# A two-layer attention and expert block: value products in two halves, other load and copy order

## The diff under test

Five things are moved; no arithmetic changes. The second `values` call of a unit goes behind the unit's last `scores_b` piece. The copy of the transposed queries (`qB_copy`) goes from VectorE to ScalarE, between the exponentials 1 and 2 of a unit; the copy of the value results (`o_copy`) goes from ahead of exponential 3 to behind it. The four loads of the first expert weights start as soon as the context has landed, ahead of all DMA transposes, and those of the second start behind all transposes. GpSimd cuts three groups of queries and keys ahead of the units in place of two. The products with the two gates, which stood together at unit 10, go to three places: ahead of the units, and in units 8 and 9.

```diff
+            sp.wait_ge(ld_c1, 16)
+            for n in range(PIECES):
+                load_piece(n)
             sp.wait_ge(pads_ready, 2)
             sp.wait_ge(qpads_ready, 1)
             for group in range(1, GROUPS):
                 transpose_group(group)
-                if group >= 3:
-                    load_piece(group - 3)
-            for n in range(GROUPS - 3, 2 * PIECES):
+            for n in range(PIECES, 2 * PIECES):
                 load_piece(n)
...
-            def fold_gates():
+            def fold_norm():
 
                 pool.wait_ge(ld_row, 16)
                 pool.wait_ge(tanh_ready, 1)
-                pool.wait_ge(ld_x, 16)
-                pool.wait_ge(t0_read, reads_up_to(T0_ORDER, ("bvo", 0)))
                 pool.tensor_scalar(gam2[:, :], gamma, tg[:, 1:2], None, ALU.mult).then_inc(folded, 1)
                 pool.tensor_scalar(bet2[:, :], beta, tg[:, 1:2], None, ALU.mult).then_inc(folded, 1)
+
+            def fold_bias():
+
+                pool.wait_ge(t0_read, reads_up_to(T0_ORDER, ("bvo", 0)))
                 link(pool.tensor_tensor(tbo[:, :], bo, bvo[:, :], ALU.add))
                 link(pool.tensor_scalar(tbo[:, :], tbo[:, :], tg[:, 0:1], None, ALU.mult))
+
+            def gated_input():
+
+                pool.wait_ge(ld_x, 16)
                 pool.tensor_tensor(xg[:, :, :], xs[:, :, :], tbo[:, :].unsqueeze(1).broadcast_to([P, B * QT, D]),
                                    ALU.add).then_inc(folded, 1)
...
-            for group in range(1, 3):
+            fold_norm()
+            for group in range(1, 4):
                 for keys in (False, True):
                     cut_half(group, keys)
             for i in range(UNITS):
-                if i == 10:
-                    fold_gates()
...
-                if i // 2 + 3 < GROUPS:
-                    cut_half(i // 2 + 3, i % 2 == 1)
+                if i // 2 + 4 < GROUPS:
+                    cut_half(i // 2 + 4, i % 2 == 1)
+                if i == 8:
+                    fold_bias()
+                if i == 9:
+                    gated_input()
...
+            def qB_copy(i):
+
+                act.wait_ge(t0_filled, uses_up_to(T0_ORDER, ("max", i)))
+                if i >= RING:
+                    act.wait_ge(b_filled, CH * (i - RING + 1))
+                act_copy(qB[:, i % RING, :], T0b[:, 0:S]).then_inc(t0_read, 1)
...
             for i in range(UNITS):
                 exps(i, 0)
                 if EARLY.get(i) == ("attnT", 0):
                     attnT_copy(0)
                 exps(i, 1)
+                if i + 1 < UNITS:
+                    qB_copy(i + 1)
                 exps(i, 2)
                 if i == 0:
                     v_copy(1)
+                exps(i, 3)
                 if i % 4 == 1 and 5 <= i < UNITS - 2:
                     o_copy(("O", (i - 5) // 4))
                 if i == UNITS - 1:
                     o_copy(("Oq", 6))
-                exps(i, 3)
...
-                if i + 1 < UNITS:
-                    qB_copy(i + 1)
...
                 if q >= 0:
                     values(q, r)
-                    values(q, r + 1)
                 if i + 1 < UNITS:
                     max_stack(i + 1)
                 scores_b(i, 2)
                 if i + LEAD < UNITS:
                     scores_a(i + LEAD, 1)
                 scores_b(i, 3)
+                if q >= 0:
+                    values(q, r + 1)
```

More of the change, by code:

```diff
@@ L516, in _ @@
             act.wait_ge(t0_read, reads_up_to(T0_ORDER, ("bvo", 0)))
-            act.wait_ge(t0_filled, uses_up_to(T0_ORDER, ("max", 0)))
-            act_copy(qB[:, 0, :], T0b[:, 0:S]).then_inc(t0_read, 1)
+            qB_copy(0)
             for i in range(UNITS):
@@ L665, in max_low @@
                                         ALU.subtract).then_inc(m_ready, 1)
[L667 to L672, removed]
             def o_view(name):
```

## The computation

```python
def reference(x, ctx, g_xattn, g_ffn, ...):          # x (2,256,128), ctx (2,512,128)
    q = split_heads(layernorm(x) @ Wq.T + bq)        # 16 heads of 8
    k, v = split_heads(ctx @ Wk.T + bk), split_heads(ctx @ Wv.T + bv)
    attn = softmax(q @ k.T / sqrt(8)) @ v
    x = x + tanh(g_xattn) * (merge(attn) @ Wo.T + bo)
    y = layernorm(x)
    rw = softmax(y.mean(axis=1) @ Wr + br)           # one choice of 2 of 8 experts per batch
    moe = sum over the top 2 e: share_e * (gelu(y @ W1[e] + b1[e]) @ W2[e] + b2[e])
    return x + tanh(g_ffn) * (layernorm(moe + y) * gamma + beta)
```

## The kernel as it stood

| what | before |
|---|---|
| median of three runs | 98.71 us |
| the profiled execution: its own time, its span | 97.16 us, 95.1 us |
| TensorE matmuls busy | 76.7 us (81%) |
| VectorE busy | 67.4 us (71%) |
| ScalarE busy | 56.4 us (59%) |
| GpSimd busy | 44.1 us (46%) |
| the 64 exponentials, L451 | 35.5 us, ScalarE idle before them 16.2 us |
| the 15 copies to qB on VectorE, L672 | 4.3 us |
| granted TensorE clock, mean | 0.992 |

### Its profile

The page is one execution under the profiler, slowest core; times in us unless marked ns, Lnnn a source line. Parts: engine busy times, 40 slices in busy tenths (PEclk is TensorE's granted clock), DMA queues, the critical chain, the costliest instruction groups (busy, mean ns, idle before and its releaser), DMA issues.

```text
span 95.1 us, 2083 instructions
## 1 busy us (share of the span) xinstructions
PE 76.7 (81%) x697; PEld 43.5 (46%) x697; DVE 67.4 (71%) x164; ACT 56.4 (59%) x116; POOL 44.1 (46%) x116
## 2 busy tenths in 40 slices
PE   5939479967987785989768879779999998999930
PEld 1239254623433332534323435333443596989930
DVE  3287669997898886899875848994475175366781
ACT  3204455496577668566964739668678675289400
POOL 6571886015754765365648963144521014440440
PEclk9999999999999999999999999999999999999996
DMA  1860037500338589498198589700000000000011
GB/s 53 298 241 0 0 78 143 110 0 0 62 60 193 136 63 236 110 197 176 22 134 239 98 190 386 315 12 0 0 0 0 0 7 0 0 3 3 0 55 55
DMA packets 13802, 8.74 MB, mean 92 GB/s; under 512 B 11616, under 2 KB 12128, under 8 KB 13792
## 3 DMA queue, kind: packets, MB, share of 16 engines
q1 hardware_dynamic: 13504, 8.02, 36.8%
q10 hardware_dynamic: 288, 0.60, 1.7%
HBM read 5.60 MB, written 0.26 MB: 62 GB/s over the span
## 4 chain that ended last, share of the span: by engine, by line
PE 55%; DVE 10%; DMA 10%; POOL 9%; ACT 7%; issue 6%; POOLq 1%; SPq 0%; DVEq 0%; ACTq 0%
PE bankV L968 10%; PE bankB L956 9%; PE T L887 7%; PE pairA L931 6%; DMA cT<-ctx_in 5%; ACT pr L451 4%; DMA kT<-kst 4%; PE pairA L1014 4%; DVE nmax L651 3%; PE bankV L874 2%; PE bankB L879 2%; PE pairA L968 2%; PE bankB L1014 2%; PE pairA L1029 2%; PE T L989 1%
## 5 line engine op out<-in xcount | busy, mean ns | idle before, releaser
L451 ACT ACTIVATE pr<-bankB 128x512 f32<-128x512 f32 x64 | 35.5, 598 | 16.2 <-PE bankB L956 15.5
L651 DVE TENSOR_REDUCE nmax<-pairA 128x2 f32<-128x1024 f32 x32 | 38.4, 1221 | 5.8 <-PE pairA L931 5.7
L956 PE MATMUL bankB<-qB,kT 64*128 64x256 bf16 x128 | 21.5, 271 | 6.2 <-ACT pr L451 6.1
L931 PE MATMUL pairA<-kT,qT 64*128 64x512 bf16 x64 | 16.1, 379 | 2.5 <-DMA kT<-kst 1.5
L968 PE MATMUL bankV<-pr,vx 128*9 128x256 f32 x224 | 14.7, 380 | 0.0
L956 PEld LDWEIGHTS bankB<-qB,kT 64*128 64x128 bf16 x128 | 7.2, 94 | 15.0 <-DVE qB L672 8.1
L342 POOL CAST qst<-nmax 128x4 bf16<-128x4 f32 x14 | 2.8, 200 | 21.0 <-DVE nmax L651 21.0
L318 POOL TENSOR_TENSOR rstd<-veps,half 128x2 f32<-128x2 f32 (+1 forms) x8 | 5.0, 627 | 12.9 <-DVE veps L588 7.8
L968 PEld LDWEIGHTS bankV<-pr,vx 128*9 128x9 f32 x224 | 4.7, 89 | 5.7 <-issue 2.7
L672 DVE COPY qB<-T 128x256 bf16<-128x256 bf16 x15 | 4.3, 288 | 4.0 <-PE T L887 4.0
L1014 PE MATMUL pairA<-h2T,w1e 128*128 128x256 f32 x24 | 6.7, 388 | 0.0
(11 more groups left out here) (152 smaller groups left out, 130.6 us busy)
## 6 DMA issues: line engine op xcount, KB each, us to landing
w1s<-w_in SPq DMA_DIRECT2D x4, 512.0 KB, 5.1
w2s<-w_in SPq DMA_DIRECT2D x4, 512.0 KB, 6.1
cT<-ctx_in SPq DMA_DIRECT2D x2, 256.0 KB, 5.2
row<-rows_in ACTq DMA_DIRECT2D x1, 325.0 KB, 5.2
w<-w_in ACTq DMA_DIRECT2D x1, 256.0 KB, 3.5
xs<-x_in SPq DMA_DIRECT2D x1, 256.0 KB, 3.3
out_dram<-yo SPq DMA_DIRECT2D x4, 64.0 KB, 1.5
qT<-qst SPq DMA_TRANSPOSE x7, 3.6
```

The source lines that it names most:

```text
L451: nc.scalar.activation(pr[:, q % 2, (i % 2) * 2 + j, 2 * half_:2 * half_ + 2, :], bankB[k % 2][:, :].rearrange("p (t s) -> p t s", t=2), A ...
L651: nc.vector.reduce_max(nmax[:, i, t, :], pairA[c % PAIRS][:, :, :], axis=AX.X, negate=True).then_inc(a_read, 1)
L931: last = nc.tensor.matmul(pairA[c % PAIRS][:, j, :], qT[rows, i, t * P:(t + 1) * P], kT[rows, i, :], start=True, stop=True)
L956: last = nc.tensor.matmul(bankB[c % 2][:, t * S:(t + 1) * S], kT[rows, i, kt * P:(kt + 1) * P], qB[rows, i % RING, :], start=True, stop=True)
```

## Expected

A TensorE-ScalarE loop bounds steady units; 13 units at 2.7 us plus 2.5 plus 1.5 make about 39 us, saving 5.5. Less 0.8 us at the start, net about 5: 93.8 us, range 91.2 to 97.0.

## Measured

Faster: a run takes 5.9% less time than it did.

The kernel after takes 92.09 us as the median of four runs (91.86 to 92.67), the kernel before 98.77 us on the same occasions (97.3 to 99.56). The ratio is 0.9405, with a 95% interval of 0.9268 to 0.9543. The profiled execution took 92.03 us and its span is 89.9 us, against 97.16 and 95.1 us before. So the two traces account for 5.2 us; the medians lie 6.7 us apart because the profiled execution of the kernel before was faster than all four of its timed ones.

What follows compares the result with a forecast made beforehand.

Steps and rivals of the forecast that it cites:

- The loop of TensorE and ScalarE: Steady units: both value calls, query transpose, score piece and third exponential block set 3.09 us; moving half the values gives 2.7.
- the loop of the maxima: Steady units: VectorE maxima (1.23 us), two GpSimd columns, transpose and two score pieces, estimated at some 2.65 us.
- The value of the earlier cuts: Steady units: cutting one group earlier, with weight loads moved from between transposes, should remove the late key transpose stall (4.06 us).
- The weight loads: Moved from between transposes to help remove the key stall; loaded early, they and the third group may cost 0.8 us.
- The query copy: Steady units: one copy on ScalarE, 0.28 us, beside 2.24 us of exponentials, making 2.52 us, about 2.6 with gaps.
- the prediction's other side: Early loads delay first transposes some 3 us; ScalarE's copy makes exponentials wait, unit stays 3.1 us; ends near 99 us.
- The gate products: Steady units: the gate products are among the stalls above 3.09 us per unit; spreading them should remove theirs.
- The sum: Unit 2 to unit 15 value blocks: 13 times 2.7 plus 2.5, 37.6 us, plus 1.5 us: about 39, saving 5.5.
- 2.5 us of copies: Unit 2 to unit 15: value copies, attention transpose and projection still put some 2.5 us on ScalarE.
- queues that still meet: Unit 2 to unit 15: an allowance of 1.5 us on top of the 37.6 us sum.
- The end: The expert stage was to stay as it is.
- The start: 2 MB of early weight loads and the third group cut before the first maxima may cost 0.8 us.

## Review

### Why the prediction was right, and where its steps missed

The prediction was 93.8 us with a range of 91.2 to 97.0 us; 92.09 us was measured against 98.77 us, ratio 0.9405. The total and the direction held. Its account of which parts bring the gain did not hold in all steps.

**The main cause.** Two parts of the change bring most of the 6% together, and neither brings it alone. Moving the second half of the value products behind the last score piece shortens a steady unit from 3.09 to 2.70 us, because ScalarE no longer waits for scores that stand behind both halves and TensorE no longer waits for ScalarE's third block. Cutting the stacks of queries and keys one group further ahead keeps their DMA transposes in time for that pace: without it TensorE's matmuls wait 3.6 us for transposed keys. With the halves alone in the old kernel the time was 96.3 us (ratio 0.986); with all of the change but the halves (and the value copy that goes with them) it was 96.69 us (0.9886); with all but the earlier cuts it was 96.63 us (0.9879); with the whole change, 92.09 us (0.9405). A kernel with these two parts and nothing else was not run; by the traces some 1.1 to 1.4 us of the gain belong to a third part, the spread gate products (below).

**The loop of TensorE and ScalarE: right.** It was said that the old unit is set by a loop of both value calls, a transpose, a score piece and one block of exponentials, at 3.09 us, and that it would fall to about 2.7 us. The new unit takes 2.70 us in the kernel after, and 3.08 us again with the halves put back together. The limit behind it was not named: the prediction put ScalarE at some 2.6 us and the loop of the maxima at 2.65 us, while TensorE's own work fills the unit (7.99 of 8 us busy). A half of the values took 0.55 us in the chain, not the 0.49 us of the prediction, and the copy of the queries on ScalarE took 0.38 us on the timeline, not the 0.28 us that the chain gave for a copy of this size (the chain counts only the part of a piece that lies on it); the second cost nothing that the time shows (see the query copy below).

**The value of the earlier cuts: mis-sized.** The step reads "Cutting one group earlier and taking the weight loads from between the transposes should remove the first", the stall for a late key transpose. The stall did go: in the kernel after TensorE nowhere waits for keys. But the step valued the cuts by the stalls of the old trace, as a term to be added to the faster pace. Over the thirteen units from the first value block of unit 2 to that of unit 15 (the stretch) stalls fell only from 4.3 to 3.0 us, which makes the cuts look small beside the pace's 4.9 us. But their worth depends on the pace. With only the cuts put back, the stretch grew by 3.62 us and TensorE's matmuls waited 3.6 us for keys, three times; in the old kernel they had waited 1.5 us, twice. A key transpose landed 3.0 to 5.2 us after its issue at the old pace and 3.0 to 5.4 us at the new one, while the units that need it now come 0.4 us sooner each.

**The weight loads: wrong as a help, and as a risk.** They were to help when taken from between the transposes and to cost part of 0.8 us at the start. With only the loads put back the kernel took 92.24 us (ratio 0.9454) and its stretch was 38.13 us against 38.15 us. The first value block of unit 2 started at 24.69 us with the early loads and at 24.89 us without them. The prediction named it as a chance that early loads hold up the first transposes by 3 us. The second transpose of queries was issued at 16.29 us with them and at 14.75 us without, 1.5 us apart, and TensorE waited for neither.

**The query copy: no part of the gain.** In the old trace TensorE's weight loads waited 8.1 us for that copy. With the copy back on VectorE the new kernel took 91.81 us (0.9383). There TensorE's weight loads wait only 2.5 us for it, with the same copy in the same place, and they wait 2.5 us as well in the old kernel with the halves alone: most of the 8.1 us belonged to the loop through the late value blocks and was put down to the last step of it. Nor did the copy on ScalarE keep a unit at 3.1 us, as the prediction's other side had it.

**The gate products: right in kind.** With loads, cuts and products all undone, unit 12 came 4.51 us behind unit 11 (54.41 to 58.92 us) instead of 3.12 us, so spreading them is worth about 1.4 us of that trace, and 1.1 us by the trace with the halves alone (4.24 us in place of 3.12 us). It was not run by itself; the times of the two kernels with and without the products spread, both with late cuts (they differ in the loads too), are 96.63 and 97.15 us and their intervals overlap. So what it is worth in time is not shown.

**The sum.** For the stretch 39 us was forecast and 38.15 us measured: beyond thirteen units at the pace the forecast allowed 2.5 us of copies and 1.5 us for queues that still meet, and 3.0 us in all were left. The end was forecast as unchanged, and behind unit 15 some 0.7 us are lost, since TensorE waits there twice for exponentials between the last two halves (0.54 and 0.38 us). The start was to cost 0.8 us for the weight loads and the third group cut ahead. It cost 0.46 us between the two profiled executions, and mostly for another reason, the clock at the start (last section): among the five traces with the same slow start, the first value block of unit 2 came at 25.43 to 25.49 us with two groups cut ahead and at 25.67 and 25.68 us with three, so the third group costs some 0.2 us. The stretch came out 0.9 us shorter than forecast and the end 0.7 us longer, so it is in part luck that the net gain of the two traces, 5.2 us, lies so near the forecast of about 5 us.

### What to carry to other kernels

When an engine's list is reordered so that a loop gets faster, work out again for the new pace every producer that was "just in time": here three key transposes made their units wait 0.7 to 2.3 us each once units came 0.4 us sooner, and with the halves alone only 1.4% of the 6% was left. Parts of a change can be worth a little over 1% each alone and 6% together, so test them both alone in the old kernel and taken out of the new one. A wait that the trace puts down to a small copy (8.1 us here) says where the loop closes, not what makes it long.

### What the runs showed of the hardware that was not expected

**The first projections run at two speeds.** Up to the first maxima the code on TensorE is the same in all kernels, yet the first value block of unit 2 starts anywhere from 24.23 to 25.68 us. Busy time from 6 to 9 us of the kernel before, and then of the kernel after:

```profile
6.00:9.00 3.00, 2.67 (x21) 2.52 (x22) 2.29 (x7) 0.97 (x3) 0.96 (x2) 1.00 0.12 40
```

```profile
6.00:9.00 3.00, 2.73 (x17) 2.76 (x18) 2.21 (x6) 0.97 (x3) 2.15 (x4) 0.71 0.41 115
```

The granted clock of the kernel after is 0.71 there, part of the time at the lower of the two levels (1.2 GHz), after TensorE had sat 1.90 us idle for the context (1.56 us in the kernel before, whose clock stayed at 1.00); its first four query projections took 1.06 us where the kernel before needed 0.68 us. The kernel after with the loads put back shows 0.72 in the same stretch, so the early loads are not what lowers it.

The other five runs are slow from the first projection on. This is the group of the first four context projections in the kernel before and in the run with the halves alone:

```profile
6.33 0.68 PE L879 MATMUL bankB<-w,cT 128*128 128x128 f32 x4 [1.56 <-DMA cT<-ctx_in]
```

```profile
6.28 1.19 PE L879 MATMUL bankB<-w,cT 128*128 128x128 f32 x4 [1.51 <-DMA cT<-ctx_in]
```

TensorE's idle time ahead of the group, 1.51 and 1.56 us, does not tell the two apart. The clock column reads 1.00 in the slow case too, but this is no measurement: the traces of these five runs hold no clock record before 9.9 us, and a stretch without a record counts as 1.00. In the run with the halves alone, the eight projections that follow at 10.31 us took 1.06 us, as the same eight did in the kernel before. That the slow groups ran at the lower level is therefore an inference from their durations. The profiled execution of the kernel before had the fastest start of all eight, and most of the 1.2 to 1.5 us by which the five runs reach unit 2 later than it is no cost of their code.

By the Trainium skill, "TensorE: Matmul & The Clock Gate" (Part 1: The HAM clock gate), the clock gate has only two settings, 1.2 and 2.4 GHz. The same section says that the moment at which the clock rises differs from run to run. The trace of the kernel after, with 0.68 us for its first four projections and 1.06 us for four of the same size behind them, agrees with two settings; no kernel was profiled twice here, so the difference from run to run is not shown.

**Key transposes of the same size land after 3.0 to 5.4 us.** The issue itself mostly takes some 1.2 us on the queue. In the run with the cuts back the one issued at 33.40 us landed after 5.43 us with no weight load near, and in the run with the halves alone its counterpart, issued at 33.32 us, after 4.85 us with one weight load issued 4.1 us before it and one 1.3 us behind it. What makes just these long is open. The Trainium skill, "Perfetto Trace Analysis" (DMA Instruction — HWDGE), says that the issue's duration leaves out the moving of the data, "So a DMA instruction that looks "fast" in the profile may still be waiting for SDMA execution"; the 1.23 us of issue against 5.43 us to landing agree with it, and only the landing says whether a transpose is in time.
